# First attention: denominators from V's unused columns, two chunks of heads per output tile, a VectorE shuffle

### Which function is being tuned?

```python
def attn(x):                                    # x: 32 sequences of 256 x 128, 16 heads of 8
    q, k, v = heads(x @ W_qkv.T)
    q, k = rope(q), rope(k)
    scores = einsum('bhqd,bhkd->bhqk', q, k) / sqrt(8)
    p = softmax(where(causal, scores, -inf))
    return einsum('bhqk,bhkd->bhqd', p, v) @ W_out.T

x = x + attn(layernorm(x))                      # the stage that the change touches
x = x + ffn(layernorm(x))                       # two layers of windowed attention and MLP
```

### Which lines change?

V's tile has 32 columns per head. Heads of an even chunk put their 8 columns of V at 0 to 7 and have ones at 16 to 23, heads of an odd chunk put V at 8 to 15 and have ones at 24 to 31; the rest is zero. Two chunks accumulate into one PSUM tile, whose rows 0 to 15 of each 32 are then outputs and rows 16 to 31 their denominators. A VectorE shuffle within each 32 partitions copies the denominators to the rows of their outputs; Ln, Exp and product run twice per sequence instead of four times, and the projection has two parts instead of four. The copy of V becomes two instructions. The slots of inversion and product change.

```diff
 def weigh(s, c, par):
     pe.wait_ge(p_set, count(s, 16, 4 * c + 3))
...
-    if c > 0 or live(s - 1):
-        pe.wait_ge(oT_set, count(s, 4, c - 1))
-    for half in range(2):
-        for kt in range(2):
-            for j in range(4):
-                h = 4 * c + j
-                lhs = v[par][:, kt, h, :] if half == 0 else ones[:]
-                dst = bank_o[32 * j:32 * j + 32, half * T + kt * 128:half * T + 256]
...
+    if c == 2 or c == 0 and live(s - 1):
+        pe.wait_ge(oT_set, count(s, 2, c // 2 - 1))
+    for kt in range(2):
+        for j in range(4):
+            h = 4 * c + j
...
+            last = nc.tensor.matmul(bank_o[32 * j:32 * j + 32, kt * 128:256], v[par][:, kt, h, :], src,
+                                    start=(c % 2 == 0 and kt == 0), stop=(c % 2 == 1 and kt == 1), skip_group_check=True)

 def project_out(s, i):
...
-    for c in range(CHUNKS):
+    for e in range(2):
...
+def align_den(s, e):                    # VectorE
+    dve.wait_ge(o_mm, count(s, 4, 2 * e + 1))
+    if e == 1 or live(s - 1):
+        dve.wait_ge(logd_set, count(s, 2, e - 1))
+    dve.sem_inc(dve_held, 1)
+    nc.vector.stream_shuffle(den[:], bank_o[:, 0:T], [16 + i % 16 for i in range(32)]).then_inc(den_set, 1)

 # VectorE, slots of a period (row_max of an even slot stands ahead of these)
-if k == 13 and live(p - 1):
-    normalize(p - 1, 0)
-if k in (1, 5, 9) and live(p - 2):
-    normalize(p - 2, 1 + k // 4)
+if k in (1, 9) and live(p - 2):
+    align_den(p - 2, k // 9)
+if k in (3, 10) and live(p - 2):
+    normalize(p - 2, k // 10)

 def invert_den(s, e):                   # ScalarE
-    act.wait_ge(o_mm, count(s, 4, c))
+    act.wait_ge(den_set, count(s, 2, e))
...
-    nc.scalar.activation(log_den[:], bank_o[:, T:2 * T], ACT.Ln).then_inc(logd_set, 1)
+    nc.scalar.activation(log_den[:], den[:], ACT.Ln).then_inc(logd_set, 1)
...
 # ScalarE, slots
-        nc.scalar.activation(v[par][:, :, :, 0:DA],
-                             bank_7[:, 0:T].rearrange("p (t h d) -> p t h d", t=2, d=DA),
-                             ACT.Copy).then_inc(v_set, 1)
-if k == 12 and live(p - 1):
-    invert_den(p - 1, 0)
-if k in (0, 4, 8) and live(p - 2):
-    invert_den(p - 2, 1 + k // 4)
+        for b in range(2):
+            nc.scalar.activation(v_half(par, b)[:, :, :, DA * b:DA * b + DA],
+                                 bank_7[:, 0:T].rearrange("p (te b j d) -> p te b j d", b=2, j=4, d=DA)[:, :, b],
+                                 ACT.Copy).then_inc(v_set, 1)
+if k in (1, 9) and live(p - 2):
+    invert_den(p - 2, k // 9)
 if k == 1 and live(p + 1):              # the copy of xT, unchanged
```

More of the change, by code:

```diff
@@ L135, in attention_stage @@
         w_v = sb("w_v", [128, 128])
-        w_out = sb("w_out", [128, CHUNKS, 128])
+        w_out = sb("w_out", [128, 2, 128])
         rope_c = sb("rope_c", [128, 2, T])
@@ L143, in attention_stage @@
         sel = sb("sel", [128, 2, 2, CHUNKS, 128], F32R)
-        ones = sb("ones", [128, 32])
         xn = sb("xn", [128, TILES, D])
@@ L167, in attention_stage @@
         probs = sb("probs", [128, 8, 384])
+        den = sb("den", [128, T])
         log_den = sb("log_den", [128, T])
         inv_den = sb("inv_den", [128, T])
-        oT = sb("oT", [128, CHUNKS, T])
+        oT = sb("oT", [128, 2, T])
         pair_s, pair_p = quad[:, 0:2, 0:384], quad[:, 2:4, 0:384]
@@ L213, in attention_stage @@
         o_mm = sem("o_mm")
+        den_set = sem("den_set")
         logd_set = sem("logd_set")
@@ L228, in e_head, with v_half @@
             return (p - 1, k - LAG) if k >= LAG else (p - 2, 16 - LAG + k)
+        def v_half(i, b):
+            return v[i][:].rearrange("p t (e b j) w -> p (t e) b j w", e=2, b=2)[:, :, b]
         def rows(seq):
@@ L265, in _ @@
         def _(pool):
-            nc.gpsimd.memset(v[0][:], 0.0).then_inc(const_set, 1)
-            nc.gpsimd.memset(v[1][:], 0.0).then_inc(const_set, 1)
-            nc.gpsimd.memset(ones[:], 1.0).then_inc(const_set, 1)
+            for i in range(2):
+                nc.gpsimd.memset(v[i][:, :, :, 0:16], 0.0).then_inc(const_set, 1)
+                for b in range(2):
+                    for cols, value in ((slice(16, 24), 1.0 - b), (slice(24, 32), float(b))):
+                        nc.gpsimd.memset(v_half(i, b)[:, :, :, cols], value).then_inc(const_set, 1)
             nc.gpsimd.memset(eps[:], EPS).then_inc(const_set, 1)
@@ L329, in _ @@
             pe.wait_ge(const_in, 16 * N_CONST)
-            pe.wait_ge(const_set, 4)
+            pe.wait_ge(const_set, 11)
             pe.wait_ge(sel_set, 1)
@@ L335, in transpose_x @@
                 if live(s - 2):
-                    pe.wait_ge(v_set, count(s - 2, 1))
+                    pe.wait_ge(v_set, 2 * count(s - 2, 1))
                 elif live(s - 1):
@@ L360, in project_v @@
                 else:
-                    pe.wait_ge(v_set, count(s - 1, 1))
+                    pe.wait_ge(v_set, 2 * count(s - 1, 1))
                 for i in range(TILES):
@@ L463, in weigh @@
                 if c == 0:
-                    pe.wait_ge(v_set, count(s, 1))
-                if c > 0 or live(s - 1):
-                    pe.wait_ge(oT_set, count(s, 4, c - 1))
-                for half in range(2):
-                    for kt in range(2):
-                        for j in range(4):
-                            h = 4 * c + j
-                            lhs = v[par][:, kt, h, :] if half == 0 else ones[:]
-                            dst = bank_o[32 * j:32 * j + 32, half * T + kt * 128:half * T + 256]
-                            src = probs[:, h % 8, 0:256] if kt == 0 else probs[:, h % 8, 256:384]
-                            last = nc.tensor.matmul(dst, lhs, src, start=(kt == 0), stop=(kt == 1), skip_group_check=True)
+                    pe.wait_ge(v_set, 2 * count(s, 1))
+                if c == 2 or c == 0 and live(s - 1):
[3 more added lines that the diff above has]
+                        h = 4 * c + j
+                        src = probs[:, h % 8, 0:256] if kt == 0 else probs[:, h % 8, 256:384]
+                        last = nc.tensor.matmul(bank_o[32 * j:32 * j + 32, kt * 128:256], v[par][:, kt, h, :], src,
+                                                start=(c % 2 == 0 and kt == 0), stop=(c % 2 == 1 and kt == 1), skip_group_check=True)
                 last.then_inc(o_mm, 1)
@@ L489, in project_out @@
             def project_out(s, i):
-                pe.wait_ge(oT_set, count(s, 4, 3))
+                pe.wait_ge(oT_set, count(s, 2, 1))
                 if i == 1:
@@ L496, in project_out @@
                     pe.wait_ge(xa_set, count(s - 1, 1))
-                for c in range(CHUNKS):
-                    last = nc.tensor.matmul(bank_m[:, i * 128:(i + 1) * 128], oT[:, c, i * 128:(i + 1) * 128],
-                                            w_out[:, c, :], start=(c == 0), stop=(c == CHUNKS - 1))
+                for e in range(2):
+                    last = nc.tensor.matmul(bank_m[:, i * 128:(i + 1) * 128], oT[:, e, i * 128:(i + 1) * 128],
+                                            w_out[:, e, :], start=(e == 0), stop=(e == 1))
                 last.then_inc(out_mm, 1)
@@ L584, in add_max, with normalize @@
                 nc.vector.tensor_tensor(q, q.bitcast(F32), bank_m[:].rearrange("p (a t) -> p a t", a=2), ALU.add).then_inc(mx_set, 1)
-            def normalize(s, c):
-                dve.wait_ge(invd_set, count(s, 4, c))
-                if c == 0 and live(s - 1):
+            def align_den(s, e):
[4 more added lines that the diff above has]
+                nc.vector.stream_shuffle(den[:], bank_o[:, 0:T], [16 + i % 16 for i in range(32)]).then_inc(den_set, 1)
+            def normalize(s, e):
+                dve.wait_ge(invd_set, count(s, 2, e))
+                if e == 0 and live(s - 1):
                     dve.wait_ge(out_mm, count(s - 1, 2, 1))
-                nc.vector.tensor_tensor(oT[:, c, :], bank_o[:, 0:T], inv_den[:], ALU.mult).then_inc(oT_set, 1)
+                nc.vector.tensor_tensor(oT[:, e, :], bank_o[:, 0:T], inv_den[:], ALU.mult).then_inc(oT_set, 1)
             def period(p, par):
@@ L631, in _ @@
             nc.scalar.preload_act_table_set("natural_log_exp_and_others")
-            act.wait_ge(const_set, 4)
+            act.wait_ge(const_set, 11)
             def rsqrt_var(s, mv, lv, rs, mv_sem, lv_sem, rs_sem, used):
@@ L649, in exp_head, with invert_den @@
                 nc.scalar.activation(probs[:, h % 8:h % 8 + 2, :], pair_p, ACT.Exp, scale=SCALE_A).then_inc(p_exp, 1)
-            def invert_den(s, c):
-                act.wait_ge(o_mm, count(s, 4, c))
-                if c > 0 or live(s - 1):
-                    act.wait_ge(invd_set, count(s, 4, c - 1))
-                nc.scalar.activation(log_den[:], bank_o[:, T:2 * T], ACT.Ln).then_inc(logd_set, 1)
-                act.wait_ge(logd_set, count(s, 4, c))
-                if c > 0 or live(s - 1):
-                    act.wait_ge(oT_set, count(s, 4, c - 1))
+            def invert_den(s, e):
```

(12 more changed lines are left out.)

### What did one profiled run look like?

How to read it: one execution, slowest core, us unless ns; L and a number is a source line. 1 busy time by engine, 2 the same in 40 slices (tenths; PEclk the granted TensorE clock), 3 DMA queues, 4 the chain that set the end, 5 groups by cost and what they waited for, 6 DMA issues and landing times. The chain is left out here.

```text
span 2611.7 us, 82084 instructions
## 1 busy us (share of the span) xinstructions
PE 2368.1 (91%) x29440; PEld 1841.1 (70%) x29440; DVE 1640.1 (63%) x3922; ACT 1387.4 (53%) x2865; POOL 966.5 (37%) x1608
## 2 busy tenths in 40 slices
PE   5999999999857999999999949769999999999599
PEld 3666666666635777777877739757787777777499
DVE  3666766666635666666666627556666666666276
ACT  2666666666633555445544438635554455554276
POOL 2445444544423333333333205433333333333055
PEclk7999999999987999999999979879999999999899
DMA  3000000000010000000000001100000000000001
GB/s 101 2 1 0 0 0 0 0 0 0 1 33 1 2 1 0 0 0 0 0 0 0 1 14 31 51 1 2 1 0 0 0 0 0 0 0 1 15 27 38
DMA packets 31913, 21.15 MB, mean 8 GB/s; under 512 B 3484, under 2 KB 29896, under 8 KB 31688
## 3 DMA queue, kind: packets, MB, share of 16 engines
q1 hardware_dynamic: 31816, 19.86, 2.5%
HBM read 10.94 MB, written 8.39 MB: 7 GB/s over the span
## 5 line engine op out<-in xcount | busy, mean ns | idle before, releaser
L757 POOL TENSOR_TENSOR b_unit<-b_rot_c,b_rot_s 128x256 f32<-128x256 f32 x512 | 364.0, 732 | 742.7 <-DVE b_rot_s L1058 538.2
L555 DVE TENSOR_REDUCE a_row_max<-quad 128x2 f32<-128x256 f32 (+1 forms) x512 | 261.2, 552 | 141.2 <-PE quad L446 141.1
L276 POOL TENSOR_SCALAR_AFFINE_SELECT a_probs<-a_probs 128x256 f32<-128x256 f32 x512 | 199.8, 408 | 322.1 <-ACT a_probs L649 322.0
L1157 ACT ACTIVATE b_log_den<-bank 128x256 f32<-128x256 f32 x256 | 98.7, 385 | 392.0 <-PE bank L925 390.8
L1057 DVE TENSOR_TENSOR b_rot_c<-bank,b_tab_c 128x512 f32<-128x512 f32 x256 | 176.6, 690 | 195.6 <-ACT b_sq_all L1169 195.6
L1082 DVE TENSOR_TENSOR b_oT<-bank,b_inv_den 128x256 f32<-128x256 f32 x256 | 108.8, 425 | 261.5 <-ACT b_inv_den L1161 261.5
L649 ACT ACTIVATE a_probs<-quad 128x768 f32<-128x768 f32 x256 | 206.6, 807 | 104.3 <-PE quad L422 100.2
L1169 ACT ACTIVATE b_sq_all<-bank 128x512 f32<-128x512 f32 x256 | 152.0, 594 | 198.6 <-PE bank L815 190.4
L1021 DVE TENSOR_REDUCE b_row_max<-quad 128x4 f32<-128x512 f32 (+1 forms) x256 | 198.9, 819 | 85.9 <-PE quad L877 85.9
L1150 ACT ACTIVATE b_probs<-quad 128x1280 f32<-128x1280 f32 x128 | 158.5, 1238 | 129.3 <-PE quad L907 129.2
L925 PE MATMUL bank<-b_probs,b_v 128*64 128x192 f32 (+1 forms) x2048 | 195.6, 312 | 5.7 <-DVE b_oT L1082 5.7
(11 more groups left out here) (181 smaller groups left out, 6429.5 us busy)
## 6 DMA issues: line engine op xcount, KB each, us to landing
out<-c_res SPq DMA_DIRECT2D x64, 128.0 KB, 1.8
xa<-L_attn_x_dram SPq DMA_DIRECT2D x32, 128.0 KB, 2.1
a_sel_raw<-a_sel_dram SPq DMA_DIRECT2D x1, 1024.0 KB, 6.4
b_sq_all<-b_w_qk_dram SPq DMA_DIRECT2D x2, 512.0 KB, 3.9
c_w<-c_w_dram SPq DMA_DIRECT2D x2, 342.0 KB, 2.9
b_rope<-b_rope_dram SPq DMA_DIRECT2D x1, 512.0 KB, 3.5
b_sq_all<-b_w_v_dram SPq DMA_DIRECT2D x2, 256.0 KB, 4.1
b_w_o<-b_w_o_dram SPq DMA_DIRECT2D x2, 256.0 KB, 3.4
```

What stands on the lines that cost most here:

```text
L276: nc.gpsimd.affine_select(out=diag, in_=diag, pattern=[[0, 2], [1, 128]], compare_op=ALU.is_ge, fill=0.0, base=0, channel_multiplier=-1).t ...
L555: nc.vector.tensor_reduce(row_maxs[par][:, i, h:h + 2], pair_s[:, :, cols], AX.X, ALU.max).then_inc(max_set, 1)
L757: nc.gpsimd.tensor_tensor(g["unit"][u][:, half, :], g["rot_c"][u % 2][:, half, :], g["rot_s"][u % 2][:, 1 - half, :], ALU.add).then_inc(s_ ...
```

### How fast was the old version?

| | |
|---|---|
| time, median of 3 runs | 2611.49 us (2610.95 to 2611.55) |
| the profiled execution: its own time / its span | 2613.31 us / 2611.7 us |
| mean granted TensorE clock, whole span | 0.961 |
| stretch 150 to 750 us (first attention, 600 us): busy | PE 542.5, DVE 406.3, ACT 381.4, POOL 294.3 us |
| the same stretch: granted clock | 0.99 |
| two starts of a period (the pair of scores of slot 0) | 400.85 and 422.82 us |
| mean ns there: row maximum L555 (two per pair) / exponential L649 | 552 / 807 |
| Ln L656 / Exp L660 / product L590 / copy of xT L694 | 384 / 417 / 423 / 366 |
| longest waits there: DVE row maximum for scores; ACT exponential for transposed scores | 103.6 us; 82.7 us |

### What happened to the run time?

New time over old: 1.0226, so slower.

The changed kernel takes 2670.72 us (2670.04 to 2673.77, 4 runs) against 2611.52 us: a ratio of 1.0226, 95% interval 1.0211 to 1.0241, or 59 us slower. Nearly all of it lies in the first attention: from the scores of the third sequence to those of the last it takes 693.4 us instead of 638.3 us; what follows takes 1904.1 us against 1902.7 us.

What follows compares the result with a forecast made beforehand. In the first attention neither TensorE nor VectorE is full; which engine ends each of eight steps last counts. Per sequence 0.2 + 0.5 - 1.1 = -0.4 us, -12 us in all: 2600 us, range 2568 to 2630.

Steps and rivals of the forecast that it cites:

- the sum: First attention, per sequence: 0.2 + 0.5 - 1.1 = -0.4 us, -12 us over 32 sequences.
- both new waits: Transposed scores wait 0.9 us behind ScalarE's queue; output projection starts 1 us later, behind the late last product.
- Most of the removed 3.4 us of TensorE work vanishes: First attention: fully exposed, removed TensorE work would give almost 4 us per sequence; most was expected to vanish.
- Slots 0 and 2 together: First two steps: VectorE is busy without a gap, a 0.42 us shuffle replaces the product, nothing is won.
- The step of slot 4: Transposed scores wait 0.9 us for ScalarE; less the ones pass's 0.7 us, the step loses 0.2 us.
- slot 10 was forecast 0.5 us longer: Last product behind row maximum: output projection starts 1 us later, half its length returns, 0.5 us lost.
- slot 12 was forecast 1.1 us shorter: Step with one weighing and the 1.16 us projection: drops by 0.7 + 0.45 us, 1.1 in the sum.
- slots 6 and 8 were to stay as they were: The two steps after slot 4: a gapless VectorE chain, so no change.
- the 0.9 us stall in slot 4: Transposed scores wait 0.9 us because ScalarE waits for the shuffle before Ln, Exp, xT copy and exponential.
- The way to slower that was named, a dear shuffle: Shuffle costs 0.5 us more than the product: +0.1 to +0.3 us per sequence, about 2618 us; any slowdown over 0.2%: 0.27.

### Why was the prediction wrong?

The change was forecast to gain 12 us (2600 us) and lost 59 us. The main cause: the changed kernel, above all by its order, leaves TensorE idle in two places of every period, in slots 2 to 4 (waits of 0.60, 0.35 and 0.64 us) and behind the scores of slot 10 (1.63 us), and in most periods its clock falls to 1.2 GHz after one of them, just where TensorE itself ends the step. With matmuls on constants put into the two gaps, and no wait or order of the changed kernel altered, it took 2610.0 us instead of 2670.7 us; the granted clock in the first attention went from 0.90 to 1.00 and the period from 23.86 to 21.91 us. Four of 26 periods of the changed kernel itself run through at full clock, and they take 21.9 to 22.0 us. (The time of a slot is counted here from the scores of one pair of heads to those of the next; clocks are means from 150 to 650 us.)

- **The step that failed: the sum was made at one clock.** It took every duration from a period at full clock and moved the pieces. It saw both new waits, and sized them, but charged only their length. In the changed kernel the weighing of a chunk takes 1.51 us in places (0.86 us at full clock) and one projection 2.07 us (1.13 us). That cost, some 1.95 us a period (23.86 less 21.91), is five times the forecast gain.
- **Taking work out does not by itself drop the clock.** With the ones passes (TensorE's matmuls for the denominators) left out of the kernel before and its order kept, the granted clock stayed 1.00 and the time fell to 2569.9 us. With the ones passes put back into the changed kernel it stayed at 0.91 and the time rose to 2701.1 us. The removed work does add to the gaps: the wait of 0.60 us in slot 2 comes with it, order kept or not. But the fall doesn't need it: with the ones passes back that wait was gone, and slot 4 still took 5.9 us or more in 13 of 26 periods. In the kernel before, moving only the last product behind the row maximum cost 56 us (2670.6 us); of the 2.0 us a period, 0.9 us is the longer wait and 1.1 us the clock. The Trainium skill, "TensorE: Matmul & The Clock Gate", section "A second HAM failure mode: psum-queue depth-cycling", reports of another kernel that short idles of TensorE between groups of matmuls make its clock go back and forth between two levels; the traces here agree, with no single wait above 1.63 us in the changed kernel and a mean clock of 0.90.
- **Each of the two places drops the clock by itself.** With only the gap of slot 10 filled the time was 2671.8 us: slot 12 was short in all 26 periods, but slot 4 took over 5 us in 21. With only ScalarE's inversion moved back behind the exponential it was 2660.0 us: slot 4 was short in every period, but slots 10 and 12 took 3.55 and 4.58 us. Moving only the projection to slot 12 gave 2710.7 us; that did not undo the second gap, for TensorE then stood idle 1.23 us in slot 10, waiting for the row maximum. Both moves gave 2592.1 us and a clock of 0.96, and with the remaining gaps filled 2567.3 us and 1.00.
- **Most of the removed 3.4 us of TensorE work vanishes: right.** Leaving the ones passes out of the kernel before shortened its period by 1.5 us only, 22.01 to 20.47 us.
- **The terms at full clock, but for one, were right.** These are read from the version with both gaps filled. Slots 0 and 2 together, forecast unchanged at 5.16 us, took 5.10 us. The step of slot 4 was forecast 0.2 us longer, and was (3.61 to 3.82 us); slot 10 was forecast 0.5 us longer and was 0.4 us longer (3.04 us); slot 12 was forecast 1.1 us shorter and was (2.65 us).
- **The mis-sized term: slots 6 and 8 were to stay as they were and grew by 0.44 us** (4.81 to 5.25 us). The sum let the removed ones pass pay 0.7 us of the 0.9 us stall in slot 4. But the transposed scores of slot 6 wait for VectorE, which adds the row maxima behind slot 4's own, and that chain gives the time back: with the ones passes out of the kernel before, and no stall, slot 4 became 0.65 us shorter and slot 6 0.47 us longer. So little of the ones pass is left to pay for the stall. At full clock the order and the removed work come to 21.91 against 22.01 us a period, -0.1 instead of -0.4 us, and the filled version ends beside the kernel before.
- **The way to slower that was named, a dear shuffle, is not it.** It takes 446 ns where the product took 423 ns.

What drops the clock in one period and not in the next under the same waits stays open, and so does which of the waits of slots 2 to 4 are needed for it.

### What carries over to other kernels?

Before you move work, look at what it does to the gaps of TensorE, not only to the path: a wait in front of a stretch that TensorE bounds is paid twice, by its length and by the slower clock behind it, and the granted clock and the duration of one unchanged group of matmuls (here 0.86 or 1.51 us) show it at once. If a change that takes work out makes a kernel slower, fill the new gaps with matmuls that nothing reads as a test: if the time drops with more work, it is the clock, and the next step is to move what makes TensorE wait, as here the inversion and the projection (2670.7 to 2592.1 us, and 2567.3 us with the last gaps filled). Then look again whether TensorE's gap is gone, or only waits for something else.

### What was not expected of the hardware?

- More work made the kernel faster: 17 added matmuls a period, 61 us less (2670.7 to 2610.0 us).
- Three waits of 0.60, 0.35 and 0.64 us close together, or one of 1.63 us, were enough to halve TensorE's clock in parts of a period that is busy otherwise. The kernel before, with its waits of 0.78 us in slot 14 and about 0.7 us in slot 10, kept a clock of 1.00 from 150 to 650 us, and so did the version with both gaps filled, which still has the wait of 0.64 us.
- The shuffle of 128x256 from PSUM to SBUF takes 446 ns, and the load of its mask about 10 ns, so that moving the denominators across partitions costs as much as one product.
